# Old key and value rows gathered two neighbours to an index, and turned with a step of two

## The chip, the cores and the metric

The kernel runs on one core of a Trainium2 chip. The time is that of one execution on the device, in microseconds (us); of several runs the median counts. One execution was also recorded by the hardware profiler, and all rows below are from it. Engines go by short names: PE is TensorE's products and PEld its weight loads, DVE is VectorE, ACT is ScalarE, POOL is GpSimd, SP is SyncE, which here does nothing but issue DMAs. "SPq" and "POOLq" are the queues of instructions that issue.

## What is computed

There are 64 batches of 64 tokens with 512 features in float32, and four stages that each add to x:

```
x = x + einsum('bct,bcd->bdt', x, weights[conditions])          # a 64x64 matrix per batch
x = x + attention(x)                                            # below
x = x + einsum('bsi,bio->bso', x, W[id]) + b[id]                # one of 16 experts per batch
x = x + x @ W3.T + s * (x @ A.T) @ B.T                          # low rank, one of 8 adapters per batch

attention: q, k, v = x Wq, x Wk, x Wv   (8 query heads, 4 key heads, 64 wide), q and k normed and rotated
           k, v written into a paged pool: block_tables[b, pos // 16], row pos % 16
           keys = pool[block_tables];  allowed: pos - 256 < kpos <= pos;  softmax(q keys / 16) values
```

The pool has 4112 blocks of 16 positions. Of a batch's 257 blocks only 21, that is 336 positions (`SPAN`), can be inside the window of its 64 tokens.

## The kernel before

Two batches make a pair (128 tokens), and there are 32 pairs. The kernel has two stages with a barrier between them.

The first stage goes over the pairs with the x·W0 product, the norms, the rotation and the products for q, k and v, and leaves x1, q and the new k and v rows in HBM (`x1_d`, `qt_d`, `kv_d`). Between the pairs VectorE works out in small steps (`indices`) which rows a batch needs: `phys` is the row of the pool for each of the 336 positions, `lw` is the number of the last token that writes it, or zero. `oldi` is `phys` with a large number added where a new row replaces it, and `newi` is `lw - 1` with a large number added where nothing does; a gather skips an index that is too large. TensorE turns both (`turn_indices`) so that positions lie on partitions, in three chunks of 112 (`CH`), and they land in `idxT`.

The second stage goes over the pairs again and holds three pairs in flight: attention of pair p, output projection and expert of pair p-1, adapter of pair p-2. For each batch (below also a sequence, numbered 0 to 63) GpSimd runs the following, and its order is the order of the code:

- `held(b)`: waits until the KV buffer is free (there are four, so two pairs), then issues three indirect DMAs, each with 112 indices of 2 KB rows (keys and values of a position), which fill `KV[k][:, c, :]`, c = 0, 1, 2. Each adds 16 to `s_old[k]`.
- `places`: copies the next batch's indices.
- `fresh(b)`: waits until the old rows have landed, then issues three more gathers, of new rows from `kv_d`, over them.

TensorE's part of attention: `keys` turns 112 positions x 128 features into bank 4 (three turns for a group of heads, four groups per pair), ACT copies them to `KT`; `scores` multiplies them with the queries `QB`; VectorE adds the mask `FM` and takes the maximum; ACT takes the exponential (`PR`); VectorE normalises; `turn` turns `PR` in three pieces of 112 positions (eight groups per pair), where `PR` is the weight operand and the identity streams; ACT copies to `PT`; `values` multiplies. The order of TensorE's work is written out by hand in its `body`.

SyncE issues all other loads in the order of its code: `weights(0)` (1 MB of an expert, W2), the store, x1 (`XB1`), the next pair's queries (`QB`), its two masks (`FM`), the bias rows, `weights(1)`. Both `weights` first wait in `landed(b)` for the old rows of a batch ahead, so that the expert's load doesn't run beside that gather:

```
def landed(b):
    ahead = pr.move(1 + b)
    if not (isinstance(p, int) and ahead.n >= PAIRS):
        wait(sp, s_old[2 * ahead.par + 1 - b], at(ahead.i, 16 * NCH, 16 * NCH - 1))
```

So the queries of pair 1 stand in SyncE's queue behind the old rows of sequence 3, those of pair 2 behind sequence 5.

Of the kernel before, what the change touches and what calls it, by code (L numbers as in the profile page):

```python
# [11 lines left out]
I32 = mybir.dt.int32  # L12
F32R = mybir.dt.float32r
BF16 = mybir.dt.bfloat16
ALU = mybir.AluOpType
# [15 lines left out]
CH = SPAN // 3  # L31
NCH = 3
WSLOTS = 5
# [49 lines left out]

def exact_products(mm, out, pairs, start, stop):

    todo = [(l, r) for lh, ll, rh, rl in pairs for l, r in ((lh, rh), (lh, rl), (ll, rh))]
    for i, (l, r) in enumerate(todo):
        last = mm(out, l, r, start=start and i == 0, stop=stop and i == len(todo) - 1)  # L90
    return last


def build(nc, t, out):
    ctx = ExitStack()
    with ctx:
# [17 lines left out]
        out_v = out.rearrange("(n p) f -> n p f", p=P)  # L114
        w0_v = t["w0"].rearrange("(s c) d -> s c d", c=T)
# [8 lines left out]
        idxT = sb("idxT", [CH, 2 * NCH, NB], I32)  # L124
# [67 lines left out]
        with pa:  # L192
# [71 lines left out]
            has, oldi, newi = (flat[:, i * SPAN:(i + 1) * SPAN] for i in range(3))  # L264
# [36 lines left out]
            def _(dve):  # L301
# [58 lines left out]
                def indices():  # L360
# [81 lines left out]
                    for a, b, k in ((0, MSPLIT, 5), (MSPLIT, SLOTS, 6)):  # L442
# [5 lines left out]
                    step(v.tensor_scalar(has[:, :], lw_, 0.0, BIG, ALU.is_gt, ALU.mult))  # L448
                    yield
                    step(v.tensor_tensor(oldi[:, :], has[:, :], phys[:, :, :].rearrange("p a b -> p (a b)"), ALU.add))  # L450
# [7 lines left out]
                                  bank[7][0:CH, 0:2 * NCH * NB]).then_inc(s_idx, 1)  # L458
# [101 lines left out]
                between.update({19: go_on(2), 23: go_on(5), 26: go_on(4)})  # L560
# [215 lines left out]
            def _(pe):  # L776
# [25 lines left out]
                def turn_indices():  # L802
                    pe.wait_ge(s_prep, PREP["idx"])
                    for k, tile in enumerate((oldi, newi)):
                        for c in range(NCH):
                            a = (k * NCH + c) * NB
                            last = nc.tensor.transpose(bank[7][0:CH, a:a + NB], tile[:, c * CH:(c + 1) * CH],
                                                       ident[0:NB, 0:NB])
                    last.then_inc(s_idxT, 1)
# [50 lines left out]
        with pb:  # L860
# [5 lines left out]
            idxs = [sbt(f"idxs{i}", [CH, 2 * NCH], I32) for i in range(4)]  # L866
# [84 lines left out]
            @block.gpsimd  # L951
            def _(pool):
                def places(pr, b):
                    k, n = 2 * pr.par + b, pr.n * 2 + b

                    wait_all(pool, s_pass_pool, (s_new[k], 16 * NCH * pr.i))
                    nc.gpsimd.tensor_copy(idxs[k][:, :], idxT[:, :, bass.ds(n, 1)].rearrange("p a o -> p (a o)")
                                          ).then_inc(s_reg[k], 1)

                def body(pr, attention, dense, adapted):  # L960
                    if not attention:
                        return
                    p = pr.n

                    def used(b):

                        return 8 * (p - 2) + 4 * (b + 1)

                    def held(b):
                        k = 2 * pr.par + b  # L970

                        wait_all(pool, s_pass_pool, (s_pv, used(b)), (s_reg[k], at(pr.i, 1, 0)))
                        for c in range(NCH):
                            pool.indirect_dma_start(  # L974
                                out=KV[k][:, c, :], out_offset=None, in_=t["pool"],
                                in_offset=bass.IndirectOffsetOnAxis(ap=idxs[k][:, c:c + 1], axis=0),
                                bounds_check=NPOOL * BLOCK - 1, oob_is_err=False).then_inc(s_old[k], 16)

                    def fresh(b):
                        k = 2 * pr.par + b  # L980

                        wait_all(pool, s_pass_pool, (s_old[k], at(pr.i, 16 * NCH, 16 * NCH - 1)))
                        for c in range(NCH):
                            pool.indirect_dma_start(  # L984
                                out=KV[k][:, c, :], out_offset=None, in_=kv_d,
                                in_offset=bass.IndirectOffsetOnAxis(ap=idxs[k][:, NCH + c:NCH + c + 1], axis=0),
                                bounds_check=NB * T - 1, oob_is_err=False).then_inc(s_new[k], 16)

                    held(0)
                    places(pr, 1)  # L990
                    fresh(0)
                    held(1)
                    if not last_pair(pr):
                        places(pr.move(1), 0)
                    fresh(1)

                places(Pair(0, 0), 0)
                bodies(pool, body)

            @block.sync  # L1000
            def _(sp):
# [20 lines left out]
                def body(pr, attention, dense, adapted):  # L1022
                    p = pr.n

                    def landed(b):
                        ahead = pr.move(1 + b)
                        if not (isinstance(p, int) and ahead.n >= PAIRS):
                            wait(sp, s_old[2 * ahead.par + 1 - b], at(ahead.i, 16 * NCH, 16 * NCH - 1))
# [201 lines left out]
            def _(pe):  # L1230
# [10 lines left out]
                def keys(pr, b, gp):  # L1241
# [4 lines left out]
                    for c in range(NCH):  # L1246
                        last = nc.tensor.transpose(bank[4][:, c * CH:(c + 1) * CH],  # L1247
# [16 lines left out]
                def turn(p, u):  # L1264
                    pe.wait_ge(s_pn, at(p, 8, u))
                    wait(pe, s_pt, p * 8 + u - 1)
                    for c in range(NCH):
                        last = nc.tensor.transpose(bank[2 + u % 2][0:CH, c * P:(c + 1) * P],  # L1268
                                                   PR[u % 2][:, c * CH:(c + 1) * CH], ident[:, :])
# [173 lines left out]
```

## Time and profile before

| | before |
|---|---|
| median of 3 runs | 1145.95 us (1145.06 to 1147.52) |
| profiled execution | 1143.77 us |
| span of its instructions | 1141.9 us |
| PE / PEld busy | 1043.5 us (91%) / 707.4 us |
| DVE / ACT / POOL busy | 654.4 / 535.6 / 533.9 us |
| mean granted TensorE clock | 0.961 |
| moved by DMA | 196.15 MB |

The span runs from the first to the last instruction of the recorded execution; the 1.9 us between it and the execution's time lie around it. Busy time of PE is modelled from the starts of its products, which overlap: a busy PE is not one at its peak. The first stage ends at about 309 us. A clock of 1.00 is 2.4 GHz and 0.50 is 1.2 GHz.

### The profile page before, as it was taken

To read this page: it belongs to the slowest core of one execution; us is meant where nothing else is said; L and a number is where in the kernel's file an instruction comes from. 1 tells how busy PE (TensorE), PEld (TensorE's weight loads), DVE (VectorE), ACT (ScalarE), POOL (GpSimd) and SP (SyncE) were. 2 spreads that over 40 slices of the span, in tenths; PEclk is the share of its full clock that TensorE was granted. 3 is DMA by queue.
4 is the path that set the end of the run, shared out by engine and by line. 5 is a ranking of instruction groups with operands and counts; after the bars stand their busy time and mean duration, and the time that the engine had idled before them with its cause. 6 is when DMAs were issued, how large, how long until landed. Compare 5 with 4: busy or idle time off the path is not lost.

```text
span 1141.9 us, 23870 instructions
## 1 busy us (share of the span) xinstructions
PE 1043.5 (91%) x6440; PEld 707.4 (62%) x6440; DVE 654.4 (57%) x1888; ACT 535.6 (47%) x1336; POOL 533.9 (47%) x597
## 2 busy tenths in 40 slices
PE   3999999999437999999999999999999999999997
PEld 2766677877325566666666666666666666666654
DVE  5889796357523555555555555555555555555552
ACT  3457766465323454544454544444443444444441
POOL 1555445234555455455554554454554554554400
PEclk9999999799755999999999999999999999999999
DMA  3343533264225677676676666666666666666741
GB/s 128 109 149 115 166 115 126 83 197 141 103 63 176 169 219 217 187 213 191 199 220 198 214 185 179 221 208 192 206 193 184 217 207 199 201 181 181 228 146 44
DMA packets 95336, 196.15 MB, mean 172 GB/s; under 512 B 31346, under 2 KB 40114, under 8 KB 87110
## 3 DMA queue, kind: packets, MB, share of 16 engines
q1 hardware_dynamic: 63942, 149.49, 41.3%
q0 software_dynamic: 30784, 44.16, 14.4%
q10 hardware_dynamic: 576, 2.10, 0.5%
q8 instruction: 15, 0.25, 0.1%
q14 instruction: 19, 0.16, 0.0%
HBM read 195.08 MB, written 33.56 MB: 200 GB/s over the span
## 4 chain that ended last, share of the span: by engine, by line
PE 54%; issue 6%; DMA 6%; ACT 3%; POOL 3%; DVE 1%; SPq 0%; ACTq 0%; POOLq 0%; DVEq 0%
PE bank L90 20%; PE bank L1306 9%; PE bank L1281 7%; PE bank L1260 7%; PE bank L1268 6%; DMA KV<-in_pool,idxs 5%; PE bank L1247 3%; POOL KV L974 2%; ACT PT L1066 2%; PE bank L1237 1%; DMA FM<-mask 1%; ACT KT L1066 1%; POOL KV L984 1%; DVE SM L1144 0%; ACTq L73 0%
## 5 line engine op out<-in xcount | busy, mean ns | idle before, releaser
L984 POOL DMA_INDIRECT KV<-kv_scratch,idxs x192 | 191.9, 999 | 283.5 <-DMA KV<-in_pool,idxs 244.4
L1144 DVE CUSTOM_DVE_ANT_0 SM<-bank,FM 128x336 f32<-128x336 f32 x256 | 129.9, 507 | 192.0 <-PE bank L1260 158.6
L1066 ACT ACTIVATE PT<-bank 112x384 f32<-112x384 f32 x256 | 112.1, 489 | 263.9 <-PE bank L1268 263.2
L974 POOL DMA_INDIRECT KV<-in_pool,idxs x192 | 191.3, 996 | 93.3 <-issue 59.6
L1075 ACT ACTIVATE PR<-SM,nb 128x336 f32<-128x336 f32 x256 | 145.7, 576 | 1.1 <-DVE nb L1148 0.6
L1281 PE MATMUL bank<-PT,KV 112*64 112x128 f32 x1536 | 114.0, 285 | 17.7 <-ACT PT L1066 17.7
L1066 ACT ACTIVATE KT<-bank 128x336 f32<-128x336 f32 x128 | 57.5, 450 | 149.6 <-PE bank L1247 149.6
L1281 PEld LDWEIGHTS bank<-PT,KV 112*64 112x64 f32 x1536 | 86.6, 140 | 65.8 <-issue 39.9
L1306 PE MATMUL bank<-W,XT 128*64 128x512 f32 x512 | 123.7, 604 | 0.7 <-ACT XT L1066 0.7
L1260 PE MATMUL bank<-KT,QB 64*128 64x336 f32 x512 | 110.9, 511 | 10.8 <-ACT KT L1066 5.6
L90 PE MATMUL bank<-wqh,XTH 128*128 128x512 f32 x256 | 108.1, 422 | 8.7 <-DVE XTL L480 8.2
L1268 PEld LDWEIGHTS bank<-ident,PR 128*112 128x112 f32 x768 | 84.0, 136 | 47.3 <-issue 46.4
L1268 PE MATMUL bank<-ident,PR 128*112 128x128 f32 x768 | 112.8, 285 | 0.0
L693 POOL TENSOR_TENSOR RT<-RT,SW 128x384 f32<-128x384 f32 x32 | 32.3, 1009 | 155.4 <-DVE SW L489 155.3
L90 PE MATMUL bank<-wqh,XTL 128*128 128x512 f32 x256 | 103.4, 404 | 0.0
L90 PE MATMUL bank<-wql,XTH 128*128 128x512 f32 x256 | 103.3, 403 | 0.0
L1155 DVE TENSOR_SCALAR PR<-PR,rinv 128x336 f32<-128x336 f32 x256 | 91.4, 399 | 4.5
L1247 PE MATMUL bank<-ident,KV 112*128 112x112 f32 x384 | 65.4, 280 | 26.3 <-DMA KV<-kv_scratch,idxs 25.2
L1247 PEld LDWEIGHTS bank<-ident,KV 112*128 112x128 f32 x384 | 40.6, 144 | 64.4 <-issue 45.0
L489 DVE TENSOR_TENSOR SW<-QK,tab 128x512 f32<-128x512 f32 x64 | 38.4, 599 | 55.2 <-ACT SQ L754 54.4
L1260 PEld LDWEIGHTS bank<-KT,QB 64*128 64x128 f32 x512 | 39.9, 190 | 46.7 <-issue 35.2
L90 PEld LDWEIGHTS bank<-wqh,XTH 128*128 128x128 f32 x256 | 50.4, 197 | 25.4 <-DVE XTL L480 13.8
(157 smaller groups left out, 1914.7 us busy)
## 6 DMA issues: line engine op xcount, KB each, us to landing
W<-in_w SPq DMA_DIRECT2D x64, 1024.0 KB, 5.5
FM<-mask SPq DMA_DIRECT2D x64, 168.0 KB, 4.6
X<-in_x SPq DMA_DIRECT2D x32, 256.0 KB, 2.8
x_scratch<-X SPq DMA_DIRECT2D x32, 256.0 KB, 2.0
kv_scratch<-KVR SPq DMA_DIRECT2D x32, 256.0 KB, 2.5
qt_scratch<-QT SPq DMA_DIRECT2D x32, 256.0 KB
QB<-qt_scratch SPq DMA_DIRECT2D x32, 256.0 KB, 4.4
XB<-x_scratch SPq DMA_DIRECT2D x32, 256.0 KB
```

The costliest lines, as they stand in the source:

```text
L90: last = mm(out, l, r, start=start and i == 0, stop=stop and i == len(todo) - 1)
L974: pool.indirect_dma_start(out=KV[k][:, c, :], out_offset=None, in_=t["pool"], in_offset=bass.IndirectOffsetOnAxis(ap=idxs[k][:, c:c + 1], ...
L984: pool.indirect_dma_start(out=KV[k][:, c, :], out_offset=None, in_=kv_d, in_offset=bass.IndirectOffsetOnAxis(ap=idxs[k][:, NCH + c:NCH + c ...
L1066: return nc.scalar.activation(dst, src, ACT.Copy)
L1075: nc.scalar.activation(PR[u % 2][:, :], SM[u % 2][:, :], ACT.Exp, bias=nb[:, u:u + 1], scale=SCALE, accum_out=rs[:, u:u + 1]).then_inc(s_e, 1)
L1144: v.tensor_tensor_reduce(out=SM[u % 2][:, :], in0=bank[u % 2][:, 0:SPAN], in1=FM[k][:, :], scale=1.0, scalar=-3e38, op0=ALU.add, op1=ALU.m ...
L1155: v.tensor_scalar(PR[g2][:, :], PR[g2][:, :], rinv[:, 2 * j + g2:2 * j + g2 + 1], None, ALU.mult).then_inc(s_pn, 1)
L1247: last = nc.tensor.transpose(bank[4][:, c * CH:(c + 1) * CH], KV[k][:, c, gp * P:(gp + 1) * P], ident[0:CH, 0:CH])
L1260: mm(bank[g2][:, 0:SPAN], QB[pr.par][rows, b, 2 * gp:2 * gp + 2, :].rearrange("p c t -> p (c t)"), KT[b][rows, gp, :], start=True, stop=Tr ...
L1268: last = nc.tensor.transpose(bank[2 + u % 2][0:CH, c * P:(c + 1) * P], PR[u % 2][:, c * CH:(c + 1) * CH], ident[:, :])
L1281: last = mm(bank[5][g2 * HD:(g2 + 1) * HD, gp * P:(gp + 1) * P], KV[2 * pr.par + b][:, c, (G + g) * HD:(G + g + 1) * HD], PT[g2][:, c, :], ...
L1306: last = mm(bank[6][half * T:(half + 1) * T, :], XT2[:, k, half, :], W2[pr.par][half][:, k * D:(k + 1) * D], start=(k == 0), stop=(k == KC ...
```

## The change

The 336 positions are cut differently. Chunks 0 and 1 are now the even and the odd ones of the first 224 positions, chunk 2 is the last 112 (`chunk`). A block has 16 rows, so an even position and the odd one behind it are neighbours in the pool; the pool is also viewed as rows of 4 KB (`twin_v`), and one gather with 112 indices, half of `phys` at the even positions, brings both. A second gather brings chunk 2 by `phys` itself. Old rows are no longer left out where a new one replaces them; the new one is written over them as before, behind the same wait. `KV` holds the same bytes per buffer, but its chunks 0 and 1 are the even and odd positions, so the keys' turns write every other column of bank 4, the turns of `PR` read every other column, and the index turns read `newi` so. Scores, masks and probabilities stay in the order of positions.

```diff
+TWIN = 2 * CH
+NIDX = 2 + NCH
+def chunk(row, c):
+    return row[:, TWIN:SPAN] if c == 2 else row[:, 0:TWIN].rearrange("p (k two) -> p k two", two=2)[:, :, c]
+        twin_v = t["pool"].rearrange("(n two) f -> n (two f)", two=2)
...
-                    step(v.tensor_scalar(has[:, :], lw_, 0.0, BIG, ALU.is_gt, ALU.mult))
-                    yield
-                    step(v.tensor_tensor(oldi[:, :], has[:, :], phys[:, :, :].rearrange("p a b -> p (a b)"), ALU.add))
+                    step(v.tensor_scalar(twin[:, 0:CH], chunk(phys[:, :, :].rearrange("p a b -> p (a b)"), 0), 0.5, None,
+                                         ALU.mult))
...
-                between.update({19: go_on(2), 23: go_on(5), 26: go_on(4)})
+                between.update({19: go_on(2), 23: go_on(4), 26: go_on(4)})
...
-                    for k, tile in enumerate((oldi, newi)):
-                        for c in range(NCH):
-                            a = (k * NCH + c) * NB
-                            last = nc.tensor.transpose(bank[7][0:CH, a:a + NB], tile[:, c * CH:(c + 1) * CH],
-                                                       ident[0:NB, 0:NB])
+                    phys_ = phys[:, :, :].rearrange("p a b -> p (a b)")
+                    for i, tile in enumerate((twin[:, 0:CH], chunk(phys_, 2), *(chunk(newi, c) for c in range(NCH)))):
+                        last = nc.tensor.transpose(bank[7][0:CH, i * NB:(i + 1) * NB], tile, ident[0:NB, 0:NB])
...
-                        for c in range(NCH):
-                            pool.indirect_dma_start(
-                                out=KV[k][:, c, :], out_offset=None, in_=t["pool"],
-                                in_offset=bass.IndirectOffsetOnAxis(ap=idxs[k][:, c:c + 1], axis=0),
-                                bounds_check=NPOOL * BLOCK - 1, oob_is_err=False).then_inc(s_old[k], 16)
+                        pool.indirect_dma_start(
+                            out=KV[k][:, 0:2, :].rearrange("p c f -> p (c f)"), out_offset=None, in_=twin_v,
+                            in_offset=bass.IndirectOffsetOnAxis(ap=idxs[k][:, 0:1], axis=0),
+                            bounds_check=NPOOL * BLOCK // 2 - 1, oob_is_err=False).then_inc(s_old[k], 16)
+                        pool.indirect_dma_start(
+                            out=KV[k][:, 2, :], out_offset=None, in_=t["pool"],
+                            in_offset=bass.IndirectOffsetOnAxis(ap=idxs[k][:, 1:2], axis=0),
+                            bounds_check=NPOOL * BLOCK - 1, oob_is_err=False).then_inc(s_old[k], 16)
...
-                        wait_all(pool, s_pass_pool, (s_old[k], at(pr.i, 16 * NCH, 16 * NCH - 1)))
+                        wait_all(pool, s_pass_pool, (s_old[k], at(pr.i, 32, 31)))
...
-                            wait(sp, s_old[2 * ahead.par + 1 - b], at(ahead.i, 16 * NCH, 16 * NCH - 1))
+                            wait(sp, s_old[2 * ahead.par + 1 - b], at(ahead.i, 32, 31))
...
-                        last = nc.tensor.transpose(bank[4][:, c * CH:(c + 1) * CH],
+                        last = nc.tensor.transpose(chunk(bank[4], c),
                                                    KV[k][:, c, gp * P:(gp + 1) * P], ident[0:CH, 0:CH])
...
                         last = nc.tensor.transpose(bank[2 + u % 2][0:CH, c * P:(c + 1) * P],
-                                                   PR[u % 2][:, c * CH:(c + 1) * CH], ident[:, :])
+                                                   chunk(PR[u % 2], c), ident[:, :])
```

GpSimd's instructions where the second stage begins (`KV` is the buffer, `in_pool` the pool, `kv_scratch` the new rows, `idxs` the copied indices), before:

```order
L951 UNCONDITIONAL_BRANCH
L957 COPY idxs<-idxT 112x6
L974 DMA KV<-in_pool,idxs 112x512 x3
L957 COPY idxs<-idxT 112x6
L984 DMA KV<-kv_scratch,idxs 112x512 x3
```

and after the change:

```order
L956 UNCONDITIONAL_BRANCH
L962 COPY idxs<-idxT 112x5
L978 DMA KV<-in_pool,idxs 112x1024
L982 DMA KV<-in_pool,idxs 112x512
L962 COPY idxs<-idxT 112x5
L992 DMA KV<-kv_scratch,idxs 112x512 x3
```

One of three old gathers is gone from between the two copies, and the first is twice as wide; the fresh gathers stay where they were.

VectorE's index steps between pairs 23 and 24 of the first stage (`trig` is the storage that `lw`, `phys`, `has` and the index rows lie in), before:

```order
L444 TENSOR_SCALAR trig<-bank 64x256
L445 TENSOR_TENSOR trig<-trig,bank 64x256
L444 TENSOR_SCALAR trig<-bank 64x80
L445 TENSOR_TENSOR trig<-trig,bank 64x80
L448 TENSOR_SCALAR trig<-trig 64x336
L450 TENSOR_TENSOR trig<-trig 64x336
L452 TENSOR_SCALAR trig<-trig 64x336
L454 SCALAR_TENSOR_TENSOR trig<-trig 64x336
```

and after the change:

```order
L452 TENSOR_SCALAR trig<-bank 64x256
L453 TENSOR_TENSOR trig<-trig,bank 64x256
L452 TENSOR_SCALAR trig<-bank 64x80
L453 TENSOR_TENSOR trig<-trig,bank 64x80
L456 TENSOR_SCALAR trig<-trig 64x112
L459 TENSOR_SCALAR trig<-trig 64x336
L461 SCALAR_TENSOR_TENSOR trig<-trig 64x336
```

Two steps over 336 columns have become one over 112. On TensorE the turns stand where they stood, with the same shapes; only their columns are a step of two apart.

## Rows read from the trace of the kernel before

**Rows 1.** The page, part 1: busy us (share of the span) and number of instructions.

```profile
PE 1043.5 (91%) x6440; PEld 707.4 (62%) x6440; DVE 654.4 (57%) x1888; ACT 535.6 (47%) x1336; POOL 533.9 (47%) x597
```

**Rows 2.** The page, part 4: shares of the chain of waits by line.

```profile
PE bank L90 20%; PE bank L1306 9%; PE bank L1281 7%; PE bank L1260 7%; PE bank L1268 6%; DMA KV<-in_pool,idxs 5%; PE bank L1247 3%; POOL KV L974 2%; ACT PT L1066 2%; PE bank L1237 1%; DMA FM<-mask 1%; ACT KT L1066 1%; POOL KV L984 1%; DVE SM L1144 0%; ACTq L73 0%
```

**Rows 3.** Windows: length, busy us (instructions) per engine, clock, DMA share, GB/s.

```profile
330.00:360.00 30.00, 20.28 (x93) 12.43 (x95) 8.42 (x34) 9.97 (x28) 16.60 (x19) 0.50 0.49 143
600.00:700.00 100.00, 97.27 (x670) 62.59 (x665) 54.09 (x186) 45.33 (x129) 49.49 (x56) 1.00 0.67 201
```

**Rows 4.** Timeline of PE (start, length, [idle before]): first products of three pairs.

```profile
434.80 0.33 PE L90 MATMUL bank<-XTH,wlh 128*128 128x128 f32 x1
...
533.52 0.33 PE L90 MATMUL bank<-XTH,wlh 128*128 128x128 f32 x1 [0.47 <-DVE XTL L1138]
...
630.94 0.33 PE L90 MATMUL bank<-XTH,wlh 128*128 128x128 f32 x1
```

**Rows 5.** Timeline of POOL: the second sequence's gathers and the third's first.

```profile
321.06 0.99 POOL L974 DMA_INDIRECT KV<-in_pool,idxs  x1 [0.30 <-issue]
...
323.65 0.99 POOL L974 DMA_INDIRECT KV<-in_pool,idxs  x1 [0.30 <-issue]
...
331.41 0.99 POOL L974 DMA_INDIRECT KV<-in_pool,idxs  x1 [0.30 <-issue]
```

**Rows 6.** Timeline of PE: four starts with the idle time ahead, pairs 0 to 2.

```profile
333.49 0.79 PE L1247 MATMUL bank<-ident,KV 112*128 112x112 f32 x3 [6.87 <-DMA KV<-kv_scratch,idxs]
...
355.88 1.49 PE L1260 MATMUL bank<-KT,QB 64*128 64x336 f32 x4 [3.09 <-DMA QB<-qt_scratch]
...
381.94 0.84 PE L1260 MATMUL bank<-KT,QB 64*128 64x336 f32 x4 [1.43 <-DMA QB<-qt_scratch]
...
384.86 0.48 PE L1247 MATMUL bank<-ident,KV 112*128 112x112 f32 x3 [0.84 <-DMA KV<-kv_scratch,idxs]
```

**Rows 7.** Timeline of SP: issues in pair 0's turn.

```profile
348.01 0.36 SPq L1034 DMA_DIRECT2D W<-in_w  x1
...
348.89 0.43 SPq L1004 DMA_DIRECT2D QB<-qt_scratch  x1
```

**Rows 8.** By line L974 (old gathers), then by tile W: issue to landing.

```profile
DMA to landing us min/median/max: 3.1/4.8/7.7
...
DMA to landing us min/median/max: 5.1/5.5/6.9
```

**Rows 9.** Chain of waits in order of time (start, us, what).

```profile
450.71 6.03 DMA FM<-mask
```

**Rows 10.** Timeline of PE: turns and products of a pair in the run.

```profile
610.27 0.87 PE L1268 MATMUL bank<-ident,PR 128*112 128x128 f32 x6
...
611.21 0.39 PE L90 MATMUL bank<-wll,XTH 128*128 128x512 f32 x1
611.44 0.40 PE L90 MATMUL bank<-wlh,XTL 128*128 128x512 f32 x1
...
628.52 0.82 PE L1268 MATMUL bank<-ident,PR 128*112 128x128 f32 x6
629.17 0.45 PE L1247 MATMUL bank<-ident,KV 112*128 112x112 f32 x3
```

**Rows 11.** By line (ns min/median/max), contiguous, 10 bytes, 42 bytes; a timeline of PEld.

```profile
L807 PEld LDWEIGHTS bank<-ident,trig x6: 129/131/133, 243.9 to 244.2; 64*112 64x112 f32 x6
...
L783 PEld LDWEIGHTS bank<-v80b,later x25: 147/170/170, 167.7 to 169.5; 64*64 64x64 bf16 x25
...
L795 PEld LDWEIGHTS bank<-uc,mr x105: 189/213/217, 194.3 to 226.8; 64*64 64x64 bf16 x105
...
167.67 1.97 PEld L783 LDWEIGHTS bank<-v80b,later 64*64 64x64 bf16 x25 [0.17 <-issue]
```

**Rows 12.** By line L450 (the addition); the window of pair 23's end, columns as above.

```profile
L450 DVE TENSOR_TENSOR trig<-trig x1: 800/800/800, 240.7 to 240.7; 64x336 f32<-64x336 f32 x1
...
236.30:244.60 8.30, 8.11 (x40) 6.12 (x40) 7.55 (x19) 6.33 (x11) 3.79 (x4) 1.00 0.54 164
```

More of the change, by code:

```diff
@@ L123, in build @@
         pmf = sb("pmf", [P, 1])
-        idxT = sb("idxT", [CH, 2 * NCH, NB], I32)
+        idxT = sb("idxT", [CH, NIDX, NB], I32)
         moff = sb("moff", [1, NB], I32)
@@ L263, in build @@
             flat = trig[0:NB, :, :, :].rearrange("p a b c -> p (a b c)")
-            has, oldi, newi = (flat[:, i * SPAN:(i + 1) * SPAN] for i in range(3))
+            has, twin, newi = (flat[:, i * SPAN:(i + 1) * SPAN] for i in range(3))
             lw, phys = (flat[:, i * SPAN:(i + 1) * SPAN].rearrange("p (m u) -> p m u", u=BLOCK) for i in (3, 4))
@@ L457, in indices @@
                     v.tensor_copy(idxT[:, :, :].rearrange("p a b -> p (a b)"),
-                                  bank[7][0:CH, 0:2 * NCH * NB]).then_inc(s_idx, 1)
+                                  bank[7][0:CH, 0:NIDX * NB]).then_inc(s_idx, 1)
                     step(v.tensor_scalar(pns[:, :], pni[:, :], 4, None, ALU.arith_shift_right))
@@ L865, in build @@
             KV = [sbt(f"KV{i}", [CH, NCH, KVW]) for i in range(4)]
-            idxs = [sbt(f"idxs{i}", [CH, 2 * NCH], I32) for i in range(4)]
+            idxs = [sbt(f"idxs{i}", [CH, NIDX], I32) for i in range(4)]
             FM = [sbt(f"FM{i}", [P, SPAN]) for i in range(4)]
@@ L985, in fresh @@
                                 out=KV[k][:, c, :], out_offset=None, in_=kv_d,
-                                in_offset=bass.IndirectOffsetOnAxis(ap=idxs[k][:, NCH + c:NCH + c + 1], axis=0),
+                                in_offset=bass.IndirectOffsetOnAxis(ap=idxs[k][:, 2 + c:3 + c], axis=0),
                                 bounds_check=NB * T - 1, oob_is_err=False).then_inc(s_new[k], 16)
```

## Prediction

> **What bounds the kernel now.** I read the page first: TensorE is busy 91% of the span [rows 1]. The chain of waits by line then shows who sets the end: mostly TensorE's own lines, but 5% of the span (some 57 us) stand under the gather of old rows and 2% under its issue on GpSimd [rows 2]. The windows say where that is: from 330 to 360 us TensorE is busy for 20.28 of 30 us at half the clock, from 600 to 700 for 97.27 of 100 at the full clock [rows 3]. So the attention stage has two parts. From about 309 to 385 us GpSimd's gathers set the pace; after that TensorE runs 24.36 us per pair ((630.94 - 533.52) / 4) [rows 4] with hardly a gap, and whatever GpSimd saves there is worth nothing. A change to the gathers earns in the first part only; a change to the turns costs in the second, 32 times over.
>
> The first part, step by step. GpSimd serves one sequence after the other: three old gathers 1.3 us apart (321.06, the third at 323.65), the wait until they have landed, three fresh ones, and 10.35 us after its start the next sequence begins (321.06 to 331.41) [rows 5]. TensorE waits four times for what hangs on that [rows 6]: at 333.49 for sequence 1's rows (6.87 us); at 355.88 for pair 1's queries (3.09); at 381.94 for pair 2's queries (1.43); at 384.86 for sequence 5's rows (0.84). The queries hang on GpSimd too: SyncE first waits in `landed` for the old rows of sequence 3 (pair 1) or 5 (pair 2), then issues W2 and XB1, and only behind them QB: W2 went out at 348.01, QB at 348.89 [rows 7].
>
> **The change part by part.**
>
> *Two gathers for three.* One issue of 1.3 us (2.59 us from the first to the third) leaves each sequence [rows 5]. Nothing in the trace gathers 4 KB rows, so I bound the twin. Below: GpSimd's part and the landing stay as they are, and a sequence is 1.3 us shorter. Above: the last gather's bytes queue behind the twin's. Three gathers carry 688 KB; W2's 1024 KB land 5.1 us after their issue at best [rows 8], so two gathers' bytes need at most 2.3 us where they have had 2.59 us until now and are to have 1.3: up to 1.0 us of the gain comes back in the landing, which leaves 0.3. I take 1.0 saved per sequence, nearer the upper end, because W2's 5.1 us also hold a fixed part: a single gather of 229 KB lands after 3.1 us at best [rows 8].
>
> Now the waits in turn, with 1.0 per sequence. Sequence 1's rows come 2.0 earlier and TensorE moves by 2.0. Pair 1's queries hang on sequence 3's old rows and come 4.0 earlier; TensorE could move by 2.0 + 3.09, so it moves by 4.0. Pair 2's queries come 6.0 earlier; TensorE's own limit is 4.0 + 1.43 = 5.4. Sequence 5's rows come 6.0 earlier, the limit is 5.4 + 0.84, so TensorE ends 6.0 ahead. With 1.3 per sequence the same steps give 7.5, with 0.3 they give 1.8. From here TensorE is the bound: the next saving on GpSimd only lengthens its wait for freed KV buffers.
>
> *Late masks.* From 434.80 to 533.52 a pair takes 24.68 us, in the four after it 24.36: 1.3 us too much in all [rows 4]. The chain of waits runs there through a window mask (6.03 us from 450.71) [rows 9] that SyncE issues behind the same `landed` wait. With GpSimd 12 sequences further on, that wait ends some 6 us earlier against TensorE. I count the 1.3 as gained (bounds 0 and 1.3).
>
> *Probabilities turned with a step of two.* Here PR is TensorE's weight operand; two of three loads, 16 per pair, now step by 8 bytes. In the run a turn of 112 columns starts every 109 ns ((0.82 - 0.273) / 5, from the six of 628.52, with 0.273 for one) [rows 10], and the load of the next lies under it. Only the first load of a group that follows the scores shows: such a group of six takes 0.87 us, the one behind other turns 0.82 [rows 10]. There are three of these groups per pair, 96 in all. How much slower is a stepped load? The trace has contiguous loads of 112 columns (131 ns), loads of 64 columns with a step of 10 bytes (shortest 147) and of 42 bytes (shortest 189) [rows 11]. By the nearest, 10 bytes, the extra is 16 ns on 64 columns, 28 on 112: 96 x 28 ns = 2.7 us. By 42 bytes it is 101 ns, 9.7 us; the lower end is 0, since an 8-byte step is the tighter one. I take 2.7. A gain is excluded: the same columns are loaded from a wider stretch. The Trainium skill, "SBUF — State Buffer" (section "Door 1: The DMA port swizzle"), says that SBUF reads in lines of 16 bytes and keeps its full rate with two hits in a line. An 8-byte step has two, and by that rule the cost would be 0 and the time 2.7 us below my sum.
>
> *Keys turned into every other column of PSUM.* Two of three turns, 8 per pair, 256 in all, write bank 4 with a step of 8 bytes. No TensorE row in the trace writes PSUM with a step. A turn of 112 columns starts every 95 ns ((0.45 - 0.259) / 2) [rows 10], or 0.85 ns a column. The 512-column fp32r products start 230 ns apart (611.21, 611.44) [rows 10], 0.45 ns a column, into contiguous columns: PSUM takes results there at nearly twice the pace of a turn. If a step of two halves that pace, it just meets the turn's 0.85. So I take 0; the upper end is a doubling of the turn, 95 ns, and a gain is excluded as above.
>
> *The index steps.* VectorE loses a mask step and an addition of 0.80 us and gets a product over 112 columns; TensorE turns five index tiles for six. TensorE is busy there for 8.11 of 8.30 us [rows 12]. Cover: TensorE's own products; without it the edit would bring about 0.8 us, once. I count 0. Rows that were skipped as overwritten are now fetched (at most 4 of 336) and then overwritten, behind the same wait; SyncE and GpSimd now wait for 32 where they waited for 48, at the same place in their order.
>
> *Sum.* -6.0 - 1.3 + 2.7 = -4.6 us. The profiled execution took 1143.77 us, so 1139.2 for one like it; the median shown is 2.2 us higher (1145.95), and against that I forecast **1141.4 us**. With the bounds: 1145.95 - 7.5 - 1.3 = 1137.2 and 1145.95 - 3.0 - 1.3 + 2.7 = 1144.4 (at 0.5 per sequence).
>
> **The rivals.**
>
> *Stepped PSUM writes cost a second pass* (slower). If each of the 256 stepped turns takes 95 ns more, all of it lies on TensorE's path: +24.3 us, 1165.7. It decides from 18 ns per turn on (4.6 us / 256). For it: no row has such a write, and TensorE has no slack. Against it: the turn already runs at half the pace that PSUM takes [rows 10]. In the Trainium skill, "PSUM — Partial Sum Buffer" (section "Specifications (TRN2)") states this rule: PSUM has lines of 8 bytes, and any non-contiguous pattern slows matmuls significantly. No row of before can confirm it for turns.
>
> *Stepped loads pace the turns.* If a stepped load no longer fits under the turn before it, every one counts. The 25 loads with a step of 10 bytes take 1.97 us, (1.97 - 0.17) / 24 = 75 ns for 64 columns [rows 11], 131 for 112, 22 over the turn's 109: 512 x 22 ns = 11.3 us, 1152.7. Against it: the products between those loads have 16 columns and can't cover a load.
>
> *The twin costs GpSimd as much as two gathers*, or its bytes delay the last one: the change doesn't shorten a sequence. Then the startup gains 0 to 1.8 us, the turns still cost 2.7, and the time is 1145 to 1148.6, about 1147. For it: nothing shows what 4 KB per index costs to issue. Against it: the list of indices is as long as before, 112.
>
> **How the numbers follow.** Forecast 0.56, PSUM rival 0.25, load rival 0.09, twin rival 0.10. A difference of 0.2% (2.3 us) is about what a measurement of this kernel can tell. Of the forecast 0.52 lie below 1143.7 and 0.04 within 0.2%; of the twin rival 0.09 within it and 0.01 above; the other two are slower. So faster 0.52, same 0.13, slower 0.35. The likeliest case alone spans 1137 to 1144.4. To hold the time 8 times in 10 the range has to take in the PSUM rival at 1165.7 with 2 us for an unshortened sequence: 1137 to 1168.
>
> **What would show it.** Right: the start of GpSimd's sequences 9 to 9.7 us apart; TensorE's waits for queries near 356 and 382 nearly gone; pair 2's products starting about 6 us earlier; a pair at 24.36 to 24.5 us; a turn of three keys still 0.45 us. PSUM rival: three keys near 0.64 us and a pair near 25.1. Load rival: six probability turns near 0.95 and a pair near 24.7. Twin rival: an issue near 2 us, or a landing over 4 us, in the first sequences. My sum is wrong altogether if a sequence is shorter yet TensorE starts pair 2 at the old time, because another wait (ACT's copies, the window masks) comes last there.

## The result, and the profile after

| | before | after |
|---|---|---|
| median of 10 runs each, in turn on one chip | 1144.84 us (1143.28 to 1149.32) | 1154.93 us (1149.95 to 1161.42) |
| ratio of the times | 1 | 1.0089 (95%: 1.0064 to 1.0115) |
| profiled execution / its span | 1143.77 / 1141.9 us | 1159.0 / 1157.1 us |

The change makes the kernel 0.9% slower. The forecast was 4.6 us faster; it came out 10.1 us slower, inside the range (1137 to 1168) and on the other side of no change.

The page of after, parts 1 and 3 (DMA queue: packets, MB, share of 16 engines), to set beside [rows 1]:

```profile
PE 1049.3 (91%) x6439; PEld 713.4 (62%) x6439; DVE 652.6 (56%) x1887; ACT 533.4 (46%) x1336; POOL 470.8 (41%) x533
...
q0 software_dynamic: 28736, 60.03, 19.4%
```

The same queue on the page of before:

```profile
q0 software_dynamic: 30784, 44.16, 14.4%
```

GpSimd does lose 63 us of work, as many as 64 issues cost. But its queue moves 15.87 MB more. By 64 sequences and 2048 bytes a row these are, on average, 121 rows of 336 in each sequence, which before never left HBM. The prediction had written at most 4.

Windows of after (columns as in [rows 3]): the first part, a stretch of the run, and three places with a lower clock:

```profile
330.00:360.00 30.00, 14.10 (x89) 8.60 (x90) 8.12 (x33) 8.68 (x25) 13.13 (x16) 0.73 0.59 163
381.00:395.00 14.00, 13.50 (x56) 9.72 (x57) 4.63 (x15) 3.41 (x9) 5.07 (x6) 0.51 0.70 179
600.00:700.00 100.00, 94.80 (x635) 61.56 (x634) 52.77 (x180) 43.74 (x125) 41.74 (x48) 0.98 0.74 213
664.00:668.00 4.00, 4.00 (x13) 2.21 (x13) 0.99 (x4) 0.00 (x0) 2.98 (x4) 0.57 0.60 168
1145.00:1157.00 12.00, 8.25 (x27) 6.72 (x27) 1.81 (x5) 0.00 (x0) 0.00 (x0) 0.67 0.06 22
```

Two of these stretches in before:

```profile
381.00:395.00 14.00, 12.13 (x84) 8.89 (x84) 6.75 (x24) 5.34 (x15) 5.66 (x6) 1.00 0.57 155
...
1133.00:1141.90 8.90, 5.06 (x27) 4.08 (x27) 2.16 (x5) 0.00 (x0) 0.00 (x0) 1.00 0.08 29
```

A busy PE misleads here. From 381 to 395 us after is busier than before (13.50 against 12.13 us) and does less: 56 groups of products against 84, because its clock is almost wholly at 1.2 GHz (0.51). In the run the DMA share is 0.74 where it was 0.67.

GpSimd's timeline in after, second sequence, to set beside [rows 5]:

```profile
320.71 0.99 POOL L978 DMA_INDIRECT KV<-in_pool,idxs  x1 [0.30 <-issue]
322.00 0.99 POOL L982 DMA_INDIRECT KV<-in_pool,idxs  x1 [0.30 <-issue]
...
326.95 1.01 POOL L992 DMA_INDIRECT KV<-kv_scratch,idxs  x1 [3.76 <-DMA KV<-in_pool,idxs]
...
330.86 0.99 POOL L978 DMA_INDIRECT KV<-in_pool,idxs  x1 [0.30 <-issue]
```

The issue of 4 KB rows costs 0.99 us, as that of 2 KB rows did, and one of three is gone. The wait for the rows has grown instead, to 3.76 us from 2.67 in before:

```profile
327.51 1.01 POOL L984 DMA_INDIRECT KV<-kv_scratch,idxs  x1 [2.67 <-DMA KV<-in_pool,idxs]
```

The sequence takes 10.15 us (320.71 to 330.86) where it took 10.35.

TensorE's timeline in after, to set beside [rows 4, 6, 10]:

```profile
332.94 0.79 PE L1255 MATMUL bank<-ident,KV 112*128 112x112 f32 x3 [6.68 <-DMA KV<-kv_scratch,idxs]
...
356.94 1.49 PE L1268 MATMUL bank<-KT,QB 64*128 64x336 f32 x4 [9.92 <-DMA QB<-qt_scratch]
...
381.50 1.49 PE L1268 MATMUL bank<-KT,QB 64*128 64x336 f32 x4 [3.52 <-DMA QB<-qt_scratch]
...
387.42 0.48 PE L97 MATMUL bank<-XTH,wlh 128*128 128x128 f32 x1
...
415.11 0.33 PE L97 MATMUL bank<-XTH,wlh 128*128 128x128 f32 x1
...
562.08 0.33 PE L97 MATMUL bank<-XTH,wlh 128*128 128x128 f32 x1
...
565.76 0.92 PE L1276 MATMUL bank<-ident,PR 128*112 128x128 f32 x6
...
584.17 0.82 PE L1276 MATMUL bank<-ident,PR 128*112 128x128 f32 x6
584.82 0.45 PE L1255 MATMUL bank<-ident,KV 112*128 112x112 f32 x3
...
586.58 0.33 PE L97 MATMUL bank<-XTH,wlh 128*128 128x128 f32 x1
...
662.67 0.33 PE L97 MATMUL bank<-XTH,wlh 128*128 128x128 f32 x1 [2.50 <-DVE XTL L1146]
```

The wait of 9.92 us in front of pair 1's queries is not 6.8 us of loss against [rows 6]. What counts is when they came: 356.94 against 355.88, 1.1 us later. TensorE only got there sooner, since pair 0 ran partly at 2.4 GHz (0.73 in the first window, 0.50 in [rows 3]). Pair 2 starts at 387.42, 1.2 us later than before (386.23), and then takes 27.69 us at the low clock (387.42 to 415.11). After that a pair takes 24.50 us (562.08 to 586.58) where it took 24.36: the six turns that follow the scores take 0.92 us, where [rows 10] has 0.87. The covered six still take 0.82 and three keys 0.45.

VectorE's timeline in after has one late mask, just ahead of the stop at 662.67 and the low clock from 664 on:

```profile
660.43 0.51 DVE L1152 CUSTOM_DVE_ANT_0 SM<-bank,FM 128x336 f32<-128x336 f32 x1 [3.55 <-DMA FM<-mask]
```

So the 15.2 us between the spans are: 1.2 up to pair 2, 3.4 in pair 2 (27.69 against 24.32), 4.4 in the two pairs around that mask (53.1 against 48.7), 3.5 behind the last pair's first product (11.74 against 8.19 us, at a clock of 0.67), and the rest, 2.7, is some 0.14 a pair in the other pairs (3.9) less the 1.2 that before lost to its late masks. What is lost behind the last pair's first product is partly chance, as the runs below show.

### The profile page after: what moved, and what is told of

It reads as the page before. It is cut to its first block, busy times and chain, and to the rows that moved or that the text cites. A ratio compares the mean times of both kernels' runs of the same rounds, so it can differ in the third digit from the quotient of the medians.

```text
span 1157.1 us, 23739 instructions
## 1 busy us (share of the span) xinstructions
PE 1049.3 (91%) x6439; PEld 713.4 (62%) x6439; DVE 652.6 (56%) x1887; ACT 533.4 (46%) x1336; POOL 470.8 (41%) x533
## 4 chain that ended last, share of the span: by engine, by line
PE 61%; DMA 4%; ACT 3%; issue 3%; POOL 1%; DVE 1%; SPq 0%; ACTq 0%; POOLq 0%; DVEq 0%
PE bank L97 22%; PE bank L1314 10%; PE bank L1268 8%; PE bank L1289 8%; PE bank L1276 7%; PE bank L1255 3%; DMA KV<-in_pool,idxs 2%; ACT PT L1074 2%; PE bank L1245 2%; DMA QB<-qt_scratch 1%; ACT KT L1074 1%; DMA FM<-mask 1%; POOL KV L992 1%; POOL KV L978 0%; ACTq L75 0%
## 5 line engine op out<-in xcount | busy, mean ns | idle before, releaser
L1289 PE MATMUL bank<-PT,KV 112*64 112x128 f32 x1536 | 111.3, 280 | 17.8 <-ACT PT L1074 17.8
L1276 PEld LDWEIGHTS bank<-ident,PR 128*112 128x112 f32 x768 | 87.9, 170 | 47.0 <-issue 45.8
L1276 PE MATMUL bank<-ident,PR 128*112 128x128 f32 x768 | 116.3, 288 | 0.1
L978 POOL DMA_INDIRECT KV<-in_pool,idxs x64 | 64.1, 1002 | 66.4 <-PE bank L1289 53.7
L1255 PE MATMUL bank<-ident,KV 112*128 112x112 f32 x384 | 64.7, 278 | 25.6 <-DMA KV<-kv_scratch,idxs 24.5
L982 POOL DMA_INDIRECT KV<-in_pool,idxs x64 | 63.6, 994 | 19.5 <-issue 19.5
```

Source lines behind the costliest of these rows:

```text
L978: pool.indirect_dma_start(out=KV[k][:, 0:2, :].rearrange("p c f -> p (c f)"), out_offset=None, in_=twin_v, in_offset=bass.IndirectOffsetOn ...
L1255: last = nc.tensor.transpose(chunk(bank[4], c), KV[k][:, c, gp * P:(gp + 1) * P], ident[0:CH, 0:CH])
L1289: last = mm(bank[5][g2 * HD:(g2 + 1) * HD, gp * P:(gp + 1) * P], KV[2 * pr.par + b][:, c, (G + g) * HD:(G + g + 1) * HD], PT[g2][:, c, :], ...
```

## The experiments

Three causes were in question: the rows that are now fetched and overwritten; the turns with a step; and the twin gather itself. A fourth came up on the way: the place of the queries in SyncE's order. The table has one row per profiled execution: when GpSimd issues its first gather, when the first product of pair 2 starts, what that pair takes, what a pair takes in the run, when the last pair's first product starts, and the span. The first column is from GpSimd's timeline, the next four from TensorE's, all of one execution each; median and ratio are from several.

| kernel | first gather | pair 2 at | pair 2 | a pair in the run | last pair at | span | median | ratio to before (95%) |
|---|---|---|---|---|---|---|---|---|
| before | 310.29 | 386.23 | 24.32 | 24.36 (early ones to 24.9) | 1133.71 | 1141.9 | 1144.0 to 1144.8 | 1 |
| after | 309.27 | 387.42 | 27.69 | 24.50, twice 26.0 to 27.1 | 1145.36 | 1157.1 | 1154.93 | 1.0089 (1.0064 to 1.0115) |
| e1 all rows | 309.86 | 387.73 | 27.68 | 24.3 to 26.9 | 1151.49 | 1161.3 | 1164.90 | 1.0189 (1.0166 to 1.0213) |
| e2 plain first | 308.60 | 383.48 | 25.56 | 24.33 to 26.9 | 1139.76 | 1148.3 | 1151.85 | 1.0080 (1.0049 to 1.0110) |
| e3 skip twins | 308.40 | 379.61 | 25.75 | 24.47, once 25.9 | 1132.25 | 1142.4 | 1146.35 | 1.0022 (1.0002 to 1.0041) |
| e4 skip, plain | 308.36 | 379.12 | 27.40 | 24.36 | 1128.45 | 1138.6 | 1141.28 | 0.9979 (0.9962 to 0.9997) |
| e5 turns only | 307.44 | 381.47 | 27.53 | 24.47 | 1134.18 | 1144.0 | 1148.26 | 1.0042 (1.0026 to 1.0058) |
| e6 queries first | 308.87 | 381.58 | 27.04 | 24.47 | 1133.86 | 1144.0 | 1148.87 | 1.0039 (1.0023 to 1.0056) |
| e7 e4 + queries | 308.60 | 379.35 | 24.28 | 24.36 | 1125.55 | 1134.1 | 1136.26 | 0.9938 (0.9916 to 0.9959) |
| e7b (e7 again) | 310.08 | 379.70 | 24.28 | 24.36 | 1129.07 | 1140.8 | 1139.94 | 0.9947 (0.9926 to 0.9968) |
| e8 before + queries | 308.32 | 382.12 | 24.29 | 24.36 | 1128.35 | 1136.5 | 1138.24 | 0.9950 (0.9933 to 0.9966) |
| e8b (e8 again) | 309.75 | 380.56 | 24.28 | 24.36 | 1126.78 | 1135.0 | 1139.79 | 0.9959 (0.9941 to 0.9977) |
| e9 e2 + queries | 309.87 | 383.82 | 24.29 | 24.33 to 26.6 | 1135.77 | 1147.5 | 1144.47 | 0.9991 (0.9976 to 1.0006) |

The first gather moves too, by up to 2.9 us, though no edit aims at it; e8 and e8b, one and the same kernel, differ there by 1.4 us. So where pair 2 starts is to be read from the first gather as well as from the span's start. GpSimd's timeline in before, e4 and e5:

```profile
310.29 1.07 POOL L974 DMA_INDIRECT KV<-in_pool,idxs  x1 [0.95 <-POOL idxs L957]
...
308.36 1.07 POOL L980 DMA_INDIRECT KV<-in_pool,idxs  x1 [0.96 <-POOL idxs L964]
...
307.44 1.08 POOL L980 DMA_INDIRECT KV<-in_pool,idxs  x1 [0.95 <-POOL idxs L963]
```

From there to pair 2 it is 75.94 us in before, 71.21 in e3, 70.76 in e4 and 74.03 in e5; e8 and e8b have 73.80 and 70.81, so executions of one kernel differ by up to 3.0 us in this.

### e1: before, but nothing is skipped

```diff
-                    step(v.tensor_scalar(has[:, :], lw_, 0.0, BIG, ALU.is_gt, ALU.mult))
-                    step(v.tensor_tensor(oldi[:, :], has[:, :], phys[:, :, :].rearrange("p a b -> p (a b)"), ALU.add))
+                    step(v.tensor_copy(oldi[:, :], phys[:, :, :].rearrange("p a b -> p (a b)")))
```

> The kernel before, with one part of the change alone: old rows are no longer skipped where a new one replaces them; three gathers, contiguous turns. Theory A (the bytes: the software queue moves 60.0 MB after the change for 44.2 before, about 121 rows more per sequence, and these give back in the landing what the issue saved): a sequence takes over 11 us for 10.35, the expert loads and masks are met by longer gathers, 1147 to 1152 us. Theory B (the form: rows of 4 KB land late, the skipped rows cost nothing): a sequence of 10.35 us, 60 MB on the queue and still about 1145 us.

Measured: 1164.90 us, 1.0189 of before. Three plain gathers, plain turns, and the kernel is 21.6 us slower by this ratio, over 12 us beyond what theory A expected. The queue on e1's page moves exactly the bytes of after:

```profile
q0 software_dynamic: 30784, 60.03, 19.4%
```

GpSimd's timeline, first old gather of two sequences, and the wait between:

```profile
320.90 0.99 POOL L973 DMA_INDIRECT KV<-in_pool,idxs  x1 [0.31 <-issue]
...
327.87 1.01 POOL L983 DMA_INDIRECT KV<-kv_scratch,idxs  x1 [3.20 <-DMA KV<-in_pool,idxs]
...
331.90 0.99 POOL L973 DMA_INDIRECT KV<-in_pool,idxs  x1 [0.30 <-issue]
```

A sequence takes 11.0 us, 0.65 more than before. And the loss goes on in the run, where the prediction had GpSimd's side worth nothing. From 400 to 1100 us the waits (total us, times, longest) have SyncE's transfers late, in e1 and then in before:

```profile
DVE SM L1143 <- DMA FM<-mask: 14.5, 11, 1.8
...
PE bank L1259 <- DMA QB<-qt_scratch: 9.1, 9, 2.5
...
DVE SM L1144 <- DMA FM<-mask: 2.7, 2, 1.5
```

SyncE's `landed` waits for the old rows before it issues an expert's weights, and masks and queries queue behind it; rows that land later (6.0 us after their issue at the median in e1, 4.8 in before [rows 8]) make them late. That the skip is worth 21.6 us to the kernel before is shown; by which share through the start and by which through these waits is read from one profile only.

### e2: after, the plain chunk turned first

Only the first load of a group stands open; here it is chunk 2, which has no step.

```diff
-                    for c in range(NCH):
+                    for c in (2, 0, 1):
```

> The changed kernel with the probabilities turned in the order chunk 2, 0, 1, so that the load that nothing covers is the contiguous one. If only the uncovered first load of three groups per pair costs (0.371 for 0.322 us of its product), a pair falls from 24.51 to 24.36 us and the time by 4.7 us, to about 1150. If the stepped loads cost elsewhere too, a pair stays above 24.4. Theories A and B give the same here.

Measured: 1151.85 us, 1.0080, not told apart from after. The pace in the run is 24.33 us again, so the loads' cost is gone from it; but in the profiled execution six pairs take 25.6 to 26.9, and the waits from 400 to 1100 us say why:

```profile
DVE SM L1152 <- DMA FM<-mask: 12.4, 5, 3.5
```

With all rows fetched, a TensorE that is quicker by 0.17 us a pair meets its masks late. In this profile the gain is there and is given back.

Beside e1 this run says something on the twin gather. Both fetch all rows and neither has a stepped load standing open, but e1 takes three gathers and is 1.0189 of before, e2 takes two and is 1.0080. That is 1.1%, 12.5 us, for two gathers instead of three where all rows are fetched. With the skip in both (before and e4, below) it is 2.4 us. Why the two differ so much was not tried.

### e3: after, with the skip put back

A pair of rows is left out where both of its rows are replaced; chunk 2 is skipped row by row, as before the change.

```diff
...
+step(v.tensor_scalar(has[:, :], lw_, 0.0, BIG, ALU.is_gt, ALU.mult))
+step(v.tensor_tensor(twin[:, 0:CH], chunk(has, 0), chunk(has, 1), ALU.min))
+step(v.scalar_tensor_tensor(twin[:, 0:CH], chunk(phys_, 0), 0.5, twin[:, 0:CH], ALU.mult, ALU.add))
+step(v.tensor_tensor(twin[:, CH:2 * CH], chunk(phys_, 2), chunk(has, 2), ALU.add))
...
```

> The changed kernel, with twins skipped again where new rows replace both neighbours, and chunk 2's rows where one does. Theory A: about 45 MB on the queue, a sequence of 9.1 to 9.5 us at the start, waits for queries near 356 and 382 short, and 1140 to 1144 us (1144.8 - 7.3 + 4.7 = 1142). Theory B: the sequence stays near 10.2 us and the time at 1150 to 1155 us.

Measured: 1146.35 us, 1.0022, so 0.67% of the 0.89% (7.7 us) are the rows. It is 2.4 us above the range of theory A, and still not faster than before. Pair 2 starts at 379.61, 7.8 us before after does (6.9 counted from the first gather).

### e4: e3 and e2 together

> Both: twins skipped and the contiguous chunk turned first. Theory A: 1144.8 - 7.3 = 1137.5 us, faster than both kernels. Theory B: 1148 to 1150 us.

Measured: 1141.28 us, 0.9979, where theory A expected 1137.5. Against e3 that is 0.43%, 4.9 us, for the 96 open loads: with the rows gone the gain of e2's edit reaches the end. e4's page has the old bytes back:

```profile
q0 software_dynamic: 28736, 44.24, 14.6%
```

GpSimd's timeline in e4, a sequence from first gather to first gather:

```profile
318.73 0.99 POOL L980 DMA_INDIRECT KV<-in_pool,idxs  x1 [0.30 <-issue]
320.02 0.99 POOL L984 DMA_INDIRECT KV<-in_pool,idxs  x1 [0.31 <-issue]
...
324.13 1.01 POOL L994 DMA_INDIRECT KV<-kv_scratch,idxs  x1 [2.92 <-DMA KV<-in_pool,idxs]
...
328.04 0.99 POOL L980 DMA_INDIRECT KV<-in_pool,idxs  x1 [0.30 <-issue]
```

It takes 9.31 us, 1.04 less than in [rows 5], but this is the shortest of the first four. From the first gather of sequence 0 to that of sequence 4 e4 takes 39.60 us (308.36 to 347.96), before 42.33 (310.29 to 352.62), and e5, which keeps three gathers, 41.76 (307.44 to 349.20). So a sequence is 0.5 to 0.7 us shorter on average, where the prediction took 1.0. TensorE's timeline in e4:

```profile
351.18 1.49 PE L1270 MATMUL bank<-KT,QB 64*128 64x336 f32 x4 [5.33 <-DMA QB<-qt_scratch]
...
379.12 0.33 PE L97 MATMUL bank<-XTH,wlh 128*128 128x128 f32 x1
...
406.52 0.33 PE L97 MATMUL bank<-XTH,wlh 128*128 128x128 f32 x1
...
567.22 0.87 PE L1278 MATMUL bank<-ident,PR 128*112 128x128 f32 x6
```

The queries of pair 1 come 4.7 us earlier than in [rows 6] (351.18 against 355.88), pair 2 starts 7.1 earlier; of both, 1.9 us were there at the first gather. But pair 2 takes 27.40 us for 24.32, and its window shows the clock:

```profile
379.00:387.00 8.00, 8.00 (x34) 5.89 (x31) 2.48 (x9) 1.24 (x4) 5.15 (x6) 0.57 0.57 178
```

So 3.1 of the 7.1 us are given back at once, mostly at 1.2 GHz. In the rest up to the last pair e4 gains 1.2 (721.93 us for 723.16): the late pairs of [rows 4] are gone.

### e5: before, with the stepped turns alone

```diff
-                            last = nc.tensor.transpose(bank[7][0:CH, a:a + NB], tile[:, c * CH:(c + 1) * CH],
+                            last = nc.tensor.transpose(bank[7][0:CH, a:a + NB], chunk(tile, c),
...
-                        last = nc.tensor.transpose(bank[4][:, c * CH:(c + 1) * CH],
+                        last = nc.tensor.transpose(chunk(bank[4], c),
...
-                                                   PR[u % 2][:, c * CH:(c + 1) * CH], ident[:, :])
+                                                   chunk(PR[u % 2], c), ident[:, :])
```

> The kernel before with the other part of the change alone: three gathers with skipping, by index lists of even, odd and last positions, and keys and probabilities turned with a step of two. If the uncovered stepped loads are the whole cost of the turns, a pair takes 24.51 us and the time is 1144.0 + 4.7 = 1148.7 us; the keys' turns, which write PSUM with a step, stay at 0.51 us for three. If stepped PSUM writes cost 18 ns or more a turn, it is over 1153.

Measured: 1148.26 us, 1.0042 (3.0 to 6.6 us by its interval), 4.8 us more than before with the old three gathers and the skip: close to the 4.9 between e3 and e4. Its pair 2 starts 4.8 us earlier than before's all the same, 2.9 of them already at the first gather, so an earlier pair 2 is not by itself the mark of the twin gather. TensorE's timeline in e5: a group after the scores, then three keys:

```profile
570.45 0.92 PE L1274 MATMUL bank<-ident,PR 128*112 128x128 f32 x6
...
573.82 0.51 PE L1253 MATMUL bank<-ident,KV 112*128 112x112 f32 x3
```

### e6 to e8: queries and masks ahead of the weights

In each of them SyncE issues the next pair's queries and masks before `weights(0)` and thus before `landed`. e6 does it to after, e7 to e4, e8 to before.

```diff
+                    if attention and not last_pair(pr):
+                        queries(pr.move(1))
+                        windows(pr.move(1))
                     if attention:
                         weights(0)
...
-                    if not last_pair(pr):
-                        queries(pr.move(1))
-                        windows(pr.move(1))
```

> The changed kernel with SyncE issuing the next pair's queries and masks ahead of the expert load, so that they no longer stand behind the wait for old rows. Theory C: TensorE's waits for queries (9.92 and 3.52 us at the start) and for a late mask near 660 (3.55), with the half clock behind them, come from SyncE's order: the waits go and the time falls by 5 to 8 us, to 1147 to 1150. Theory D: TensorE only waits for the rows themselves instead: 1153 to 1156.

> Twins skipped, contiguous chunk turned first, and queries and masks ahead of the expert load. Theory C: another 4 to 6 us, 1135 to 1137. Theory D: 1140 to 1141.

> Control: the kernel before with queries and masks ahead of the expert load. Theory C: its waits for queries are short (3.09 and 1.43 us), so it gains at most 2 to 4 us: 1140 to 1142. Theory D: 1143 to 1144.

Measured: e6 1148.87 (1.0039), 0.5% better than after; e7 1136.26 (0.9938), 0.4% better than e4; e8 1138.24 (0.9950), better than before by 5.7 us and by more than was expected. e8's wait in pair 1 doesn't vanish, it changes its name, from the queries' 3.09 us in [rows 6] to the new rows:

```profile
356.92 0.79 PE L1247 MATMUL bank<-ident,KV 112*128 112x112 f32 x3 [8.66 <-DMA KV<-kv_scratch,idxs]
```

Yet pair 2 starts at 382.12, 4.1 us earlier (2.0 of them already at the first gather), since the waits in front of it are gone, and no pair in the run is over 24.36, so the late masks are gone too. In e7 pair 2 runs at the full clock from the start, which e4's does not:

```profile
379.00:393.00 14.00, 14.00 (x98) 10.06 (x94) 7.63 (x27) 5.58 (x19) 8.22 (x9) 1.00 0.78 237
```

### e9, e7b, e8b: what the rows cost then, and a repeat

e9 is after with e2's and e6's edits: all rows are fetched, no stepped load stands open, queries go first. e7b and e8b are e7 and e8 once more, on the same chip as e9.

> The changed kernel with queries and masks first and the contiguous chunk turned first: against the kernel that also skips twins (1136.26 us) only the 15.8 MB of unneeded rows are left. If they still delay the first sequences (10.2 us each for 9.3 to 10), TensorE waits longer for rows near 356 and 380 us: 1143 to 1146. If the queries had been the only way in which they cost, 1136 to 1138.

> The kernel with twins skipped, contiguous chunk first and queries first once more, beside the next one: 1136 us. If the two gathers for three are worth what the first sequences show (some 0.5 us each, four of them ahead of pair 2), it lies 2 us under the next.

> The kernel before with queries and masks first once more: 1138 us.

Measured: e9 1144.47 (0.9991), e7b 1139.94 (0.9947), e8b 1139.79 (0.9959). With the queries first the late masks are gone from e9's run, and the rows still cost 0.44% against e7b, 5 us: in the profiles pair 2 starts 4.1 us later, and one later pair takes 26.6 (the profiled execution of e9 is the longest of its twelve). e7b came out 3.9 us above what was expected, and not below e8b. e7 and e8 are not told apart: their intervals overlap in both series. Both beat before and after; the best version is about half a per cent faster than before, and most of that comes from SyncE's order. Whether the twin gather adds to it, with the skip and the queries first, stays open: pair 2 starts 0.9 to 2.8 us earlier with it, no more than e8 and e8b differ from the first gather to pair 2.

The two profiles of one and the same kernel also show how large chance is. Windows of e7 over its last pairs:

```profile
1085.00:1125.50 40.50, 35.04 (x225) 22.93 (x221) 16.94 (x50) 11.67 (x33) 0.00 (x0) 1.00 0.18 62
1125.50:1134.10 8.60, 5.05 (x27) 4.08 (x27) 1.50 (x4) 0.00 (x0) 0.00 (x0) 1.00 0.08 30
```

and of e7b:

```profile
1085.00:1129.00 44.00, 38.47 (x225) 25.83 (x225) 17.28 (x50) 12.02 (x34) 0.00 (x0) 0.92 0.18 62
1129.00:1140.80 11.80, 8.24 (x27) 6.72 (x27) 1.52 (x5) 0.00 (x0) 0.00 (x0) 0.66 0.06 22
```

From the first product of the third pair from the end (1085.55 us in e7, 1085.90 in e7b) the same work takes 48.5 and 54.9 us, 6.3 longer in e7b, at a lower granted clock. After's profiled execution has the second kind of end (0.67), before's the first. So it is not certain that 3.5 of the 15.2 us between those two spans are the change's, and the medians, 10.1 us apart, are the better measure. What decides the clock there was not tried.

## Why the prediction was wrong

**The step that failed** is in the paragraph on the index steps: "Rows that were skipped as overwritten are now fetched (at most 4 of 336)", counted at nothing. It is 121 of 336. The 336 positions hold the batch's own 64 tokens, all of which are new. And the reference draws the block tables at random from 1028 blocks, so that batches share blocks: 64 batches write 4 blocks' worth each, 256 of 1028, which by chance hits 1 - exp(-256/1028) = 22% of the other 272 positions, 60 more. 64 + 60 = 124 could have been worked out ahead; the queue shows 121. The sum on the twin stood on this too: "Three gathers carry 688 KB" is the size of the buffer, and what before fetched from the pool was 121 rows less, some 440 KB. By the ratios the rows cost 7.7 us (after against e3), 11.6 where no stepped load stands open (e2 against e4), 5 with the queries first (e9 against e7b) and 21.6 when put into before (e1). In the second sequence they take back most of what the removed issue gives: 10.15 us in after for e4's 9.31, and 11.0 in e1 for 10.35 in before.

The forecast change was -4.6 us and the measured one +10.1. Of the 14.7 us between them some 7.7 are the rows and 2.2 the stepped loads (4.9 for 2.7, below). The other 4.9 or so are what e4, which pays for neither, stays short of the 7.3 (6.0 and 1.3) that the sum had for it: it gains 2.4. So even with the rows skipped the change would not have paid, as e3 shows (1.0022).

**The twin gather** did part of what the forecast says of it, once the rows are skipped. Its issue takes 0.99 us, as assumed. But a sequence is 0.5 to 0.7 us shorter on average, where 1.0 was taken. Pair 2 is earlier by 6.6 us in e3 and 7.1 in e4; that this exceeds the 6.0 taken is luck of the profiles, for counted from the first gather it is 4.7 and 5.2, and against e5, with its three gathers, 2.8 and 3.3.

**What was missing behind it** is TensorE's clock. The sum ended with "TensorE ends 6.0 ahead" and let that run through to the end. In e4, e5, e6 and after, pair 2 then takes 27.0 to 27.7 us, and about 3 us are lost: from 379 to 387 us the granted clock is 0.57, 0.69, 0.59 and 0.62 there, and 1.00 in before. e4's net gain at the last pair is 5.3 us (1133.71 against 1128.45), which is 7.1 - 3.1 + 1.2 as above; without the 1.9 that were there at the first gather it is 3.3, and by the ratio 2.4. No run set the clock on purpose, so this price is read from the profiles and not shown by an experiment. The prediction asked whether another wait would come last at pair 2. It was not a wait.

**Late masks**: the size was right, 1.2 us in e4 for 1.3. The cause is not shown, since e5, with three gathers, has no late pair either (24.47 throughout). In after, no pair from 415.11 to 586.58 is late, as forecast (seven at 24.50 us), but with the rows a mask of 3.55 us came late at 660.43 instead and cost 4.4 with the low clock behind it.

**Stepped loads**: the place and the count were right, the size was not. Three open groups a pair take 0.05 us more each; 2.7 us had been taken, and the runs show 4.8 (e5) and 4.9 (e3 against e4). The pace of a pair, 24.47 to 24.50 us for 24.36, makes 3.5 to 4.5 us of it over 32 pairs. The weight loads by form (busy us, mean ns), in after:

```profile
L1276 PEld LDWEIGHTS bank<-ident,PR 128*112 128x112 f32 x768 | 87.9, 170 | 47.0 <-issue 45.8 <-DVE PR L1163 1.1
```

and in before:

```profile
L1268 PEld LDWEIGHTS bank<-ident,PR 128*112 128x112 f32 x768 | 84.0, 136 | 47.3 <-issue 46.4 <-DVE PR L1155 0.9
```

Two of three loads have the step. The median of one goes from 133 ns to 181, so the extra is 48 ns and 96 x 48 ns = 4.6 us; the row with a step of 10 bytes, at 28 ns on 112 columns, was not near enough. Those 28 ns also came from a bf16 load of 64 columns (147 ns) less a float32 load of 112 (131), two unlike loads [rows 11]. The rule cited from the Trainium skill, "SBUF — State Buffer" (section "Door 1: The DMA port swizzle"), that two hits in a line of 16 bytes keep the full rate, would have made it 0. For these float32 weight loads with an 8-byte step the measured 181 against 133 ns decides against it.

**Stepped PSUM writes** cost nothing, as taken: three keys at 0.45 and 0.51 us, unchanged. The rival with a second pass did not occur. The rule in "PSUM — Partial Sum Buffer" of the Trainium skill (section "Specifications (TRN2)"), that a non-contiguous pattern slows matmuls significantly, doesn't show in float32 turns into every other column.

**The other rivals.** Loads pacing the turns did not occur: covered groups stay at 0.82 us. The twin rival comes nearest, as a sequence was hardly shortened (10.15 us); but its reason was not the 4 KB rows: in e4 they land 4.5 us (median) after their issue, for 4.1 of the plain gather behind them and 4.8 in before [rows 8]. And its 1147 missed the 7.7 us of rows.

## What to carry over

Before an edit drops a filter on a gather, count what the filter held back, from the reference and from the queue's bytes; that the number of indices stays the same doesn't tell it. A gain at the start of a pipeline is worth what TensorE's clock and the transfers queued behind the same wait leave of it, so look at the granted clock of the stretch behind the gain before adding the gain to the end, and at a second profile of the same kernel before naming a cause for a microsecond or two. And where a queue issues what is needed next behind a wait for something needed later, its order comes first: here that alone gave about 5 us (e8, e8b), where the rebuilt gathers without it gave 2.4 at best (e4).

## What the runs showed of the hardware

- A float32 weight load of 112 columns for a turn takes 181 ns (median, after, two of three with a step of 8 bytes) instead of 133 (before), but hides under the turn before it: covered groups of six take 0.82 us with and without.
- An indirect gather of 112 rows costs GpSimd 0.99 us to issue whether a row has 2 or 4 KB.
- A granted clock near 1.2 GHz after TensorE had waited: 0.51 in 381 to 395 us of after, 0.57 in 379 to 387 us of e4, 0.57 in 664 to 668 us of after, each behind waits of 0.4 to 3.5 us (3.52 in after at 381.50, 0.41 and 1.39 in e4 at 374.44 and 377.90, 2.50 in after at 662.67). Before the change TensorE waits there as well (1.43 and 0.84 us, [rows 6]), and the clock behind stays at 1.00. The same kernel had its end at 1.00 once (e7) and at 0.66 once (e7b). What decides between them stays open.
